# A GRU kernel on one core: the weight loads, from 32-partition pieces on two queues to four-piece 128-partition loads on one

## The chip, the cores and the metric
The kernel runs on one core of a Trainium2 chip. The metric is the device time of one execution in microseconds (us). A profiled execution gives the trace from which all rows here come.

## What is computed
A gated recurrent unit runs over T = 512 steps for a batch of 32 with 512 features, is conditioned on one vector per batch entry, and its states are added to the input:

```python
vz = video @ C_z + b_z        # the same for vr, vh
xz = einsum('btd,de->bte', seq, W_z)   # the same for xr, xh
z = sigmoid(xz[t] + h @ U_z + vz)
r = sigmoid(xr[t] + h @ U_r + vr)
hh = tanh(xh[t] + (r * h) @ U + vh)
h = (1 - z) * h + z * hh
out[:, t] = x[:, t] + h
```

All of it is float32. There are nine weight matrices of 512 x 512 (three W, three U, three C), 1 MB each.

## The kernel before
A tile of 128 partitions holds four groups of 32 (J = 4). A state (32 x 512) is kept as 128 x 128: partition 32*j + b holds features 128*j to 128*j + 127 of batch entry b. A weight tile is `[128, Q = 4, 512]`: partition 32*j + s and slice q hold the weight's row 128*j + 32*q + s, because the stationary operands are turned in 32 x 32 blocks.

Each engine has a program of its own, and semaphores order them. SP (SyncE) issues loads and stores in a fixed order: W_r, W_z, the first block of x (`x_nat[0]`, eight steps), W_h, the conditioning vector, U_z, U_r, the three biases, C_r, C_z, C_h, U_h, then the x blocks 1 to 3, and after that one block of x and one of output for each eight steps. ScalarE (ACT) has a DMA queue of its own and issues half of every weight load. A weight load is four DMAs of 256 KB, one for each group of 32 partitions; `BY_QUEUE` gives groups 0 and 2 to SP and groups 1 and 3 to ACT. Each DMA adds 16 to the weight's semaphore, and every user waits for 64 (`16 * J` or `16 * Q`, both 64).

Ahead of the recurrence stands a prologue. VectorE (DVE) finds the largest element of W and U (L529), scales are made from them, and W, U_z and U_r are split into high and low float16 parts (ACT L407, DVE L546). TensorE (PE) multiplies the conditioning vector by the three C matrices (L255, called from L332) once each has landed (L331). DVE makes `base` of them (L561, L564) and then, in program order, the low parts of U_r and U_z (`rest_of_w(3)`, L589, and `rest_of_w(4)`, L684). PE projects three steps of x (L276); the third projection (L351) follows a sum (L350) for which ACT must have read x block 1 (L452 to L454). PE then waits for U_h (L354) and enters the loop `step` (L356), whose first matmul (L303) waits for the first state. DVE and PE are in hardware loops from there to the end. `cond_nat` (L160), `bias` (L164) and the store of the very last step (L179) are the three kinds of DMA that cover 128 partitions by a pattern of 4 x 32 rows of the memory side.

Of the kernel before, what the change touches and what calls it, by code (L numbers as in the profile page):

```python
# [5 lines left out]
def conditioned_gru_residual_kernel(nc, x, cond, W_z, U_z, C_z, b_z, W_r, U_r, C_r, b_r, W_h, U_h, C_h, b_h, out):  # L6
# [10 lines left out]
    J = P // B  # L17
    Q = P // B
    N = E // J
    G = 3  # L20
    R, Z, C = 0, 1, 2
# [11 lines left out]
    GROUPS = Q * len(PARTS)  # L33
    BEFORE_C = 3
    PE_SLOT, DVE_SLOT = 0, 8
    BY_QUEUE = {nc.sync.engine: (0, 2), nc.scalar.engine: (1, 3)}
    POW = 14
    LEAST = 2.0 ** -60
    SETS = T // SET
# [14 lines left out]
    with ctx:  # L54
        def sb(name, shape, dt=f32):
            return ctx.enter_context(nc.sbuf_tensor(name, shape, dt))

        def sem(name):
            return ctx.enter_context(nc.semaphore(name))

        u = sb("u", [P, G, Q, E])
        w_stage = sb("w_stage", [P, G, Q, E])
# [5 lines left out]
        c_w = sb("c_w", [P, G, Q, E])  # L68
# [32 lines left out]
        s_c_in, s_w_in, s_u_in = ([sem(f"{n}{g}") for g in range(G)] for n in ("s_c_in", "s_w_in", "s_u_in"))  # L101
# [35 lines left out]
        def part(j):  # L137
            return slice(B * j, B * (j + 1))
# [1 line left out]
        def cols(c):  # L140
            return slice(N * c, N * (c + 1))

        def load_weights(queue, tile, source, done):
            rows = source.rearrange("(j q s) e -> j s q e", j=J, q=Q)
            for p in BY_QUEUE[queue.engine]:
                queue.dma_start(tile[part(p)], rows[p]).then_inc(done, 16)  # L146

        block = ctx.enter_context(nc.Block())

        @block.sync  # L150
        def _(sp):
            def load_x(n, j):
                for p in range(J):
                    sp.dma_start(x_nat[j][part(p)], x_rows[n, p]).then_inc(x_in[j], 16)  # L154

            load_weights(sp, w_stage[:, R], W_r, s_w_in[R])
            load_weights(sp, w_stage[:, Z], W_z, s_w_in[Z])
            load_x(0, 0)
            load_weights(sp, w_stage[:, C], W_h, s_w_in[C])
            sp.dma_start(cond_nat[:], cond.rearrange("b (j e) -> j b e", j=J)).then_inc(s_cond_in, 16)  # L160
            load_weights(sp, u[:, Z], U_z, s_u_in[Z])
            load_weights(sp, u[:, R], U_r, s_u_in[R])
            for g, b in enumerate((b_r, b_z, b_h)):
                sp.dma_start(bias[:, g], b.rearrange("(j e) -> j e", j=J).unsqueeze(1).to_broadcast([J, B, N])).then_inc(s_bias_in, 16)  # L164
            for g, c in enumerate((C_r, C_z, C_h)):
                load_weights(sp, c_w[:, g], c, s_c_in[g])
            load_weights(sp, u[:, C], U_h, s_u_in[C])
            for n in range(1, BUFS):
                load_x(n, n)

            def block_of_steps(i, j, last):
                n = i * BODY + j
                if last and j == BODY - 1:
                    sp.wait_ge(out_ready, T - 1)
                    for p in range(J):
                        sp.dma_start(out_rows[n, p][:, 0:BLOCK - 1], result[j % OUTS][part(p), 0:BLOCK - 1])\
                            .then_inc(result_out[j % OUTS], 16)
                    sp.wait_ge(out_ready, T)
                    sp.dma_start(out_rows[n][:, :, BLOCK - 1], result[j % OUTS][:, BLOCK - 1]).then_inc(result_out[j % OUTS], 16)  # L179
                    return  # L180
                sp.wait_ge(out_ready, BLOCK * (n + 1) if last else sp.snap(BLOCK * n + BLOCK))
                if not (last and j >= BODY - BUFS):
                    load_x(n + BUFS, j % BUFS)
                for p in range(J):
                    sp.dma_start(out_rows[n, p], result[j % OUTS][part(p)]).then_inc(result_out[j % OUTS], 16)

            with nc.Fori(0, PASSES - 1, engines=[sp.engine], hint_back_edge=True) as i:
                for j in range(BODY):
                    block_of_steps(i, j, False)
            for j in range(BODY):  # L190
                block_of_steps(PASSES - 1, j, True)
            for n in range(OUTS):
                sp.wait_ge(result_out[n], 16 * J * (T // BLOCK // OUTS) + (16 if n == OUTS - 1 else 0))
# [183 lines left out]
        def _(act):  # L377
# [3 lines left out]
            def sum_x(m, c):  # L381
                nc.scalar.activation(x_abs[:], set_of(m), ACT.Abs, accum_out=x_sum[:, c:c + 1]).then_inc(x_summed, 1)
# [5 lines left out]
                nc.scalar.activation(x_parts[m % 2][:, :, 0], set_of(m), ACT.Copy, scale=x_up[m % 2][:])\  # L388
                    .then_inc(x_hi_ready, 1)

            load_weights(act, w_stage[:, R], W_r, s_w_in[R])
            load_weights(act, w_stage[:, Z], W_z, s_w_in[Z])
            load_weights(act, w_stage[:, C], W_h, s_w_in[C])
            load_weights(act, u[:, Z], U_z, s_u_in[Z])
            load_weights(act, u[:, R], U_r, s_u_in[R])
            act.wait_ge(x_in[0], 16 * J)
            sum_x(0, 1)
            act.wait_ge(x_summed, 1)
            sum_x(1, 2)
            for g, c in enumerate((C_r, C_z, C_h)):  # L400
                load_weights(act, c_w[:, g], c, s_c_in[g])
            load_weights(act, u[:, C], U_h, s_u_in[C])

            def high_w(g):
                k = SCALE_OF[g]
                act.wait_ge(s_w_up, k + 1)
                nc.scalar.activation(split_of(g, 0), stage_of(g), ACT.Copy, scale=w_up[:, k:k + 1]).then_inc(s_w_hi, 1)  # L407
# [309 lines left out]
```

## Time and profile before

| | before |
|---|---|
| median of 3 runs | 2240.12 us (2239.37 to 2241.65) |
| the profiled execution's own time | 2239.37 us |
| its span in the trace | 2237.5 us |
| PE busy, share of the span | 2183.8 us, 98% |
| granted TensorE clock, mean | 0.999 |
| prologue: from the span's start to the loop's first matmul | 63.11 us |

The span is the time from the first to the last instruction; the profiled execution's time is 1.9 us longer than it. "L276" is line 276 of the kernel. An issue is the instruction that hands a DMA to a queue; landing is when its data has arrived. "q1" is SP's DMA queue and "q10" is ACT's. The "DMA share" is the mean busy share of the core's 16 DMA engines; packets of different queues, and neighbouring packets of one, overlap a little, so that it can read above 1.

### The profile page before, as it was taken

What the parts mean: (1) busy time and instruction counts of PE and PEld (TensorE: products, weight loads), DVE (VectorE), ACT (ScalarE), POOL (GpSimd) and SP (SyncE); (2) the same over time, 40 slices, a digit from 0 to 9 for tenths busy, and PEclk for the clock granted to TensorE, in tenths of its full rate; (3) what the DMA queues carried; (4) which work ended last, traced back from release to release, by engine and by line L of the source; (5) the groups of instructions that cost most, each with busy time, mean ns of one, the idle gap of its engine ahead of it and who ended that gap; (6) DMA issues with size and microseconds to landing.
All of it is one profiled execution on the core that took longest, in us unless ns stands there. A gap on an engine that the chain in (4) does not pass through costs nothing.

```text
span 2237.5 us, 238869 instructions
## 1 busy us (share of the span) xinstructions
PE 2183.8 (98%) x107827; PEld 1799.2 (80%) x107827; DVE 1752.1 (78%) x8225; ACT 1326.1 (59%) x4623; POOL 689.0 (31%) x1546
## 2 busy tenths in 40 slices
PE   1899999999999999999999999999999999999999
PEld 1788888888888888888888888888888888888888
DVE  4677877777777777787777778778777777877876
ACT  3456666665666666666666566566666656656664
POOL 0233333333333333333333333333333333333332
PEclk9999999999999999999999999999999999999999
DMA  9101101101101101111011011011011011011000
GB/s 209 24 19 38 38 19 38 38 19 38 38 19 38 38 19 38 32 26 38 25 33 38 19 38 38 19 38 38 19 38 38 19 38 38 19 39 36 22 19 19
DMA packets 145137, 78.20 MB, mean 35 GB/s; under 512 B 8788, under 2 KB 140372, under 8 KB 144980
## 3 DMA queue, kind: packets, MB, share of 16 engines
q1 hardware_dynamic: 142388, 72.12, 13.4%
q10 hardware_dynamic: 2592, 4.72, 1.0%
q14 instruction: 149, 1.22, 0.2%
q8 instruction: 8, 0.13, 0.0%
HBM read 43.25 MB, written 33.55 MB: 34 GB/s over the span
## 4 chain that ended last, share of the span: by engine, by line
PE 97%; SPq 1%; DMA 1%; issue 0%; DVE 0%; ACT 0%; DVEq 0%
PE p_bank L276 45%; PE c_bank L266 21%; PE banks L303 16%; PE banks L312 15%; SPq L146 1%; DMA c_w<-in_L_cond_C_dram 1%; SPq L164 0%; PE p_bank L285 0%; DVE uz_lo L546 0%; DVE ur_lo L546 0%; SPq L154 0%; PE c_bank L255 0%; SPq L160 0%; DVE reset L637 0%; DVE h_lo L611 0%
## 5 line engine op out<-in xcount | busy, mean ns | idle before, releaser
L276 PE MATMUL p_bank<-w_hi,x_t 128*32 128x384 f16 x16480 | 1185.8, 326 | 0.0
L276 PE MATMUL p_bank<-w_lo,x_t 128*32 128x384 f16 x8240 | 702.4, 326 | 0.0
L276 PEld LDWEIGHTS p_bank<-w_hi,x_t 128*32 128x32 f16 x16480 | 461.6, 97 | 156.1 <-issue 0.8
L266 PEld LDWEIGHTS c_bank<-u,reset_t 128*32 128x32 f32 x32768 | 488.0, 110 | 91.0 <-DVE reset_t L639 72.1
L266 PE MATMUL c_bank<-u,reset_t 128*32 128x64 f32 x32768 | 550.3, 219 | 2.2 <-issue 2.2
L237 POOL TENSOR_TENSOR result<-x_nat,state 128x128 f32<-128x128 f32 x512 | 233.9, 457 | 996.6 <-DVE h_lo L611 994.9
L432 ACT ACTIVATE gate_r<-banks,gates_down 128x64 f32<-128x64 f32 x1024 | 265.6, 310 | 352.0 <-PE banks L303 339.0
L441 ACT ACTIVATE gate_c<-c_bank 128x64 f32<-128x64 f32 x1024 | 228.3, 223 | 295.3 <-PE c_bank L266 295.2
L223 POOL TENSOR_TENSOR kept<-keep,state 128x128 f32<-128x128 f32 x512 | 237.0, 463 | 518.8 <-ACT keep L435 518.8
L637 DVE TENSOR_TENSOR reset<-gate_r,state 128x64 f32<-128x64 f32 x1024 | 208.7, 204 | 203.4 <-ACT gate_r L432 196.1
L428 ACT ACTIVATE h_hi<-h_t 128x64 f16<-128x64 f32 x1024 | 260.7, 255 | 151.2 <-DVE h_t L669 84.1
L303 PE MATMUL banks<-ur_hi,h_hi 128*32 128x128 f16 x8192 | 298.5, 219 | 4.4 <-ACT h_hi L428 4.4
L303 PE MATMUL banks<-ur_hi,h_lo 128*32 128x128 f16 x8192 | 300.6, 222 | 0.0
L303 PE MATMUL banks<-ur_lo,h_hi 128*32 128x128 f16 x8192 | 298.3, 219 | 0.2 <-issue 0.2
L611 DVE SCALAR_TENSOR_TENSOR h_lo<-h_t,h_hi 128x64 f16<-128x64 f32 x1024 | 230.9, 226 | 81.6 <-ACT h_hi L428 80.8
L639 DVE STREAM_TRANSPOSE reset_t<-reset 128x64 f32<-128x64 f32 x1024 | 251.3, 245 | 35.4
L661 DVE TENSOR_TENSOR taken<-gate_c,gate_z 128x64 f32<-128x64 f32 x1024 | 226.5, 221 | 66.2 <-ACT gate_c L441 34.4
L276 PEld LDWEIGHTS p_bank<-w_lo,x_t 128*32 128x32 f16 x8240 | 230.3, 97 | 50.6
L669 DVE STREAM_TRANSPOSE h_t<-state 128x64 f32<-128x64 f32 x1024 | 247.2, 241 | 17.7
L210 POOL TENSOR_TENSOR x_parts<-x_whole,x_parts 128x128 f16<-128x128 f32 (+1 forms) x509 | 237.5, 467 | 27.7 <-ACT x_parts L388 27.7
L518 DVE SCALAR_TENSOR_TENSOR banks<-p_bank,x_down,base 128x256 f32<-128x256 f32 x512 | 236.5, 462 | 3.0 <-issue 3.0
L435 ACT ACTIVATE keep<-banks,gates_minus 128x128 f32<-128x128 f32 x512 | 188.0, 367 | 78.9 <-PE banks L312 77.7
(68 smaller groups left out, 2747.5 us busy)
## 6 DMA issues: line engine op xcount, KB each, us to landing
x_nat<-in_x_dram SPq DMA_DIRECT2D x256, 128.0 KB, 3.1
out_dram<-result SPq DMA_DIRECT2D x252, 128.0 KB, 2.7
w_stage<-in_L_cond_W_r_dram SPq DMA_DIRECT2D x2, 256.0 KB, 4.9
w_stage<-in_L_cond_W_r_dram ACTq DMA_DIRECT2D x2, 256.0 KB, 5.3
w_stage<-in_L_cond_W_z_dram SPq DMA_DIRECT2D x2, 256.0 KB, 8.8
w_stage<-in_L_cond_W_z_dram ACTq DMA_DIRECT2D x2, 256.0 KB, 9.2
w_stage<-in_L_cond_W_dram ACTq DMA_DIRECT2D x2, 256.0 KB, 11.4
u<-in_L_cond_U_z_dram ACTq DMA_DIRECT2D x2, 256.0 KB, 13.2
```

Of the source, the lines that this page charges most:

```text
L210: return nc.gpsimd.tensor_tensor(x_parts[k][:, part_of, 1], x_whole[k][:, part_of], x_parts[k][:, part_of, 0], ALU.subtract)
L223: nc.gpsimd.tensor_tensor(kept[:], keep[:], state[:, (tt - 1) % SLOTS], ALU.mult).then_inc(kept_ready, 1)
L237: nc.gpsimd.tensor_tensor(result[o][:, t], x_nat[j % BUFS][:, t], state[:, tt % SLOTS], ALU.add)\
L266: last = nc.tensor.matmul(c_bank[part(j), a, 0:N // HALVES], reset_t[:, part(q)], u[:, C, q, half_cols(j, a)], start=False, stop=q == Q - ...
L276: last = nc.tensor.matmul(p_bank[k][part(j), 0:G * N], x_t[:, c, part(q), a], w[b][:, :, q, cols(j)], start=f == 0, stop=f == GROUPS - 1, ...
L303: last = nc.tensor.matmul(out[part(j)], (h_hi, h_lo)[a][:, part(q)], ur[b][:, q, cols(j)], start=False, stop=n == len(passes) - 1 and q == ...
L312: last = nc.tensor.matmul(out[part(j)], (h_hi, h_lo)[a][:, part(q)], uz[b][:, q, cols(j)], start=False, stop=q == Q - 1, skip_group_check= ...
L428: nc.scalar.activation(h_hi[:, half(a)], h_t[:, half(a)], ACT.Copy, scale=2.0 ** POW)\
L432: nc.scalar.activation(gate_r[:, half(a)], banks[k][:, R, half(a)], ACT.Sigmoid, scale=gates_down[:])\
L518: V.scalar_tensor_tensor(banks[k][:, :, 0:N], p_bank[k][:, 0:GATES * N].rearrange("p (g n) -> p g n", g=GATES), x_down[d][:, W_GATES:W_GAT ...
L639: V.transpose(reset_t[:, half(a)], reset[:, half(a)]).then_inc(reset_t_ready, 1)
L669: V.transpose(h_t[:, half(a)], new[:, half(a)]).then_inc(h_t_ready, 1)
```

## The change
All weight loads move to SP, and their shape changes. Where four DMAs each filled one group of 32 partitions with four 2 KB rows per partition, four DMAs now each fill one slice q of all 128 partitions, one 2 KB row per partition, from four runs of 32 rows in memory. The bytes, their places in the tile, the number of DMAs for each weight (four of 256 KB) and the counts that the users wait for stay the same. ACT issues no DMA any more, and the order on SP stays as it was.

```diff
-    BY_QUEUE = {nc.sync.engine: (0, 2), nc.scalar.engine: (1, 3)}
...
-        def load_weights(queue, tile, source, done):
-            rows = source.rearrange("(j q s) e -> j s q e", j=J, q=Q)
-            for p in BY_QUEUE[queue.engine]:
-                queue.dma_start(tile[part(p)], rows[p]).then_inc(done, 16)
...
+            def load_weights(tile, source, done):
+                rows = source.rearrange("(j q s) e -> q j s e", j=J, q=Q)
+                for q in range(Q):
+                    sp.dma_start(tile[:, q], rows[q]).then_inc(done, 16)
...
-            load_weights(sp, w_stage[:, R], W_r, s_w_in[R])
-            load_weights(sp, w_stage[:, Z], W_z, s_w_in[Z])
+            load_weights(w_stage[:, R], W_r, s_w_in[R])
+            load_weights(w_stage[:, Z], W_z, s_w_in[Z])
             load_x(0, 0)
-            load_weights(sp, w_stage[:, C], W_h, s_w_in[C])
+            load_weights(w_stage[:, C], W_h, s_w_in[C])
             sp.dma_start(cond_nat[:], cond.rearrange("b (j e) -> j b e", j=J)).then_inc(s_cond_in, 16)
-            load_weights(sp, u[:, Z], U_z, s_u_in[Z])
-            load_weights(sp, u[:, R], U_r, s_u_in[R])
+            load_weights(u[:, Z], U_z, s_u_in[Z])
+            load_weights(u[:, R], U_r, s_u_in[R])
             for g, b in enumerate((b_r, b_z, b_h)):
                 sp.dma_start(bias[:, g], b.rearrange("(j e) -> j e", j=J).unsqueeze(1).to_broadcast([J, B, N])).then_inc(s_bias_in, 16)
             for g, c in enumerate((C_r, C_z, C_h)):
-                load_weights(sp, c_w[:, g], c, s_c_in[g])
-            load_weights(sp, u[:, C], U_h, s_u_in[C])
+                load_weights(c_w[:, g], c, s_c_in[g])
+            load_weights(u[:, C], U_h, s_u_in[C])
...
-            load_weights(act, w_stage[:, R], W_r, s_w_in[R])
-            load_weights(act, w_stage[:, Z], W_z, s_w_in[Z])
-            load_weights(act, w_stage[:, C], W_h, s_w_in[C])
-            load_weights(act, u[:, Z], U_z, s_u_in[Z])
-            load_weights(act, u[:, R], U_r, s_u_in[R])
...
-            for g, c in enumerate((C_r, C_z, C_h)):
-                load_weights(act, c_w[:, g], c, s_c_in[g])
-            load_weights(act, u[:, C], U_h, s_u_in[C])
```

## Rows read from the trace of the kernel before
**Rows 1.** The page: busy time of PE, and the chain that ended last.
```profile
PE 2183.8 (98%) x107827; PEld 1799.2 (80%) x107827; DVE 1752.1 (78%) x8225; ACT 1326.1 (59%) x4623; POOL 689.0 (31%) x1546
...
PE 97%; SPq 1%; DMA 1%; issue 0%; DVE 0%; ACT 0%; DVEq 0%
```
**Rows 2.** The chain in order of time, prologue: start us, us, what.
```profile
0.73 0.41 SPq L146
...
35.14 15.12 DMA c_w<-in_L_cond_C_dram
...
50.30 1.12 PE c_bank L255 x32
...
54.93 2.25 DVE uz_lo L546
57.18 3.23 issue
...
62.80 0.27 ACT h_hi L428
...
63.11 1.04 PE banks L303 x48
```
**Rows 3.** Busy by windows; the last columns are PE clock, DMA share, GB/s.
```profile
0.00:2.00 2.00, 0.00 (x0) 0.00 (x0) 0.00 (x0) 0.00 (x0) 1.46 (x9) 1.00 0.08 26
2.00:4.00 2.00, 0.00 (x0) 0.00 (x0) 0.00 (x0) 0.00 (x0) 0.85 (x4) 1.00 1.00 251
...
36.00:50.00 14.00, 3.79 (x64) 2.89 (x64) 5.95 (x11) 5.31 (x6) 0.00 (x0) 1.00 1.11 217
```
**Rows 4.** Busy by windows, around the last step's store (L179).
```profile
2232.00:2232.50 0.50, 0.50 (x20) 0.35 (x12) 0.44 (x3) 0.00 (x0) 0.00 (x0) 1.00 1.03 278
...
2234.80:2235.00 0.20, 0.20 (x24) 0.20 (x20) 0.00 (x0) 0.00 (x0) 0.00 (x0) 1.00 0.24 61
...
2235.20:2235.40 0.20, 0.20 (x29) 0.20 (x21) 0.00 (x0) 0.00 (x0) 0.00 (x0) 1.00 0.28 84
2235.10:2235.20 0.10, 0.10 (x24) 0.10 (x16) 0.00 (x0) 0.00 (x0) 0.00 (x0) 1.00 0.30 92
```
**Rows 5.** Bias loads by tile: SP's issues, and the wait of DVE L557.
```profile
L164 SPq DMA_DIRECT2D bias<-in_L_cond_b_r_dram x1: 895/895/895, 16.3 to 16.3; - x1
L164 SPq DMA_DIRECT2D bias<-in_L_cond_b_z_dram x1: 2872/2872/2872, 17.2 to 17.2; - x1
L164 SPq DMA_DIRECT2D bias<-in_L_cond_b_dram x1: 3867/3867/3867, 20.1 to 20.1; - x1
L557 DVE TENSOR_SCALAR bias<-bias,gates_up x1: 352/352/352, 43.6 to 43.6; 128x256 f32<-128x256 f32 x1
```
**Rows 6.** DMA queues from 28 to 34 us: packets, MB, share of 16 engines.
```profile
q10 hardware_dynamic: 680, 1.24, 99.3%
q1 hardware_dynamic: 129, 0.08, 9.5%
```
**Rows 7.** Busy by windows, the first 0.3 us in which packets move.
```profile
1.70:2.00 0.30, 0.00 (x0) 0.00 (x0) 0.00 (x0) 0.00 (x0) 0.30 (x3) 1.00 0.52 171
```
**Rows 8.** The timeline around the loop's start.
```profile
55.64 0.66 ACT L382 ACTIVATE x_abs<-x_nat 128x512 bf16<-128x512 f32 x1
...
58.38 0.37 PE L276 MATMUL p_bank<-w_hi,x_t 128*32 128x384 f16 x4
63.11 0.30 PE L303 MATMUL banks<-ur_hi,h_hi 128*32 128x128 f16 x8 [4.36 <-ACT h_hi L428]
```
**Rows 9.** L154 and out_dram by source and tile: issue to landing.
```profile
DMA to landing us min/median/max: 2.6/3.1/17.0
...
DMA to landing us min/median/max: 2.1/2.7/3.5
```
**Rows 10.** Waits of the prologue: waiter, releaser, us in total, times, longest.
```profile
ACT x_abs L382 <- DMA x_nat<-in_x_dram: 14.3, 1, 14.3
```

## The prediction

> **What bounds the kernel now.** I read the page first: PE is busy for 98% of the span and carries 97% of the chain that ended last [rows 1]. So whatever a change to the loads does, it does it in the prologue, or not at all. No weight is loaded after it. The chain in order of time shows what the prologue waits for: SP's issues, then 15.12 us for C_h, which lands at 50.25 us, then the last conditioning product, `base`, the low parts of U_r and U_z, 3.23 us of loop entry on DVE and the first state; the loop's first matmul stands at 63.11 us [rows 2]. From there to the end of the span are 2174.4 us, which the change leaves alone. The windows show that the DMA engines are saturated over nearly all of that prologue: share about 1.1 and 217 to 251 GB/s from 2 to 50 us [rows 3]. The prologue is bound by the loads. The question is then at what rate the nine weights (36 DMAs of 262,144 bytes, 9.44 MB) arrive in their new shape.
>
> **How many engines a DMA of the new shape uses.** The weights now go through a pattern whose outer dimension in memory is 4 (four runs of 32 rows) and whose tile side is 128 partitions. Three kinds of DMA in the old trace have that shape. The cleanest is the last step's store, alone on the queues: while it runs, the DMA share is 0.24 to 0.30 at 61 to 92 GB/s, where the stores just ahead of it, of the 32-partition shape, reach 1.03 and 278 GB/s [rows 4]. Since 16 saturated engines read about 1.1 [rows 3], 0.28 is four engines of 16. The biases say the same. They are only 64 KB each, yet SP stands 2.87 and 3.87 us in issuing the second and third, and DVE gets to scale them only at 43.6 us, though the last was issued by 24 us [rows 5]; from 28 to 34 us SP's queue moves 0.08 MB, although 256 KB DMAs stand behind the biases in it, while ACT's queue moves 1.24 MB over all engines [rows 6]. A few engines are the neck of SP's queue there, and SP's own issue is held up behind them. So I take it that each new weight DMA runs on four engines, the same four each time, and twelve stand idle.
>
> The Trainium skill's page DMA: Bandwidth & Descriptors (section on why a DMA increments its semaphore by 16) has the rule: a DMA is spread over the largest number of engines up to 16 that divides the slowest dimension of both sides. For 4 and 128 that is 4, and for the old 32 it is 16; the store's share of 0.28 agrees.
>
> **At what rate four engines load.** From below: with all 16 busy each engine moves 217/16 = 13.6 GB/s [rows 3], so four would give 54 GB/s. But that is a limit of the crowd, not of an engine: in the last store four engines move 84 to 92 GB/s, 21 to 23 GB/s each [rows 4], and in the first 0.3 us, with half the engines busy, 171 GB/s at a share of 0.52 is 20.6 GB/s for each busy engine, or 82 GB/s for four [rows 7]. The store has packets of 512 B; at 23 GB/s one takes 22 ns, and four of them 89 ns. A packet of 2 KB should take no longer than that, and less if part of the 22 ns is paid per packet. I choose 85 ns, which is 96 GB/s, with 82 and 104 GB/s as the ends of my own range and 54 GB/s as a rival. The four engines have 9.44 MB / 2 KB / 4 = 1152 packets each: 1152 x 85 ns = 97.9 us (90.7 at 104 GB/s, 115 at 82 GB/s).
>
> The same page's table of specifications gives about 27 GiB/s for one engine; by that figure the estimate would be 9.44 MB / 116 GB/s = 81 us.
>
> **The sum.** x block 1 stands behind all weights in SP's order. Its landing is made of: packets start at about 1.8 us (the share is 0.08 in the first 2 us [rows 3]); 97.9 us of weights; the other bytes ahead of it on the same four engines, x blocks 0 and 1 (2 x 512 KB over 16 engines, 66 KB each) and the conditioning vector and biases (4 x 64 KB over four engines, 66 KB each), 131 KB at 23 GB/s = 5.7 us, taken as 7; and the tail from last byte to semaphore, for which I take 1.5 of the shortest 2.1 to 2.6 us from issue to landing [rows 9]. That is 108.2 us. U_h lands some 1.5 us before, and C_h a further 10.9 us before, at about 96.
>
> What is late next: ACT may only then sum block 1, PE totals it and projects the third step. In the old trace ACT's sum starts at 55.64 and PE's last projection ends at 58.38 + 0.37 us [rows 8], 3.1 us later; with the wake-up, 3.2. Then PE enters its loop. What entry costs PE is not visible: between 58.75 and 63.11 it waited for the state [rows 8], so it is 0 to 4.4 us; DVE's own entry took 3.23 [rows 2]. I take 2, near the middle. The loop's first matmul comes at 108.2 + 3.2 + 2 = 113.4 us. The other path, from C_h through DVE, took 12.5 us from landing to h_hi at 62.80 [rows 2]: 96 + 12.5 = 108.5, so it hides behind the first; if it did not, the cost would be the difference, under 1 us.
>
> 113.4 - 63.1 = 50.3 us later. Added to the profiled execution's own 2239.37 us that gives 2289.7, say 2290 us. The median of the runs shown is 0.75 us above that execution, well inside what I can resolve.
>
> **Edits costed at nothing.** ACT loses 18 issues; it stood waiting 14.3 us for x block 0 behind the first ten of them [rows 10], so the saved time becomes wait. The 18 issues added to SP stand in front of a queue that is full anyway: an issue with nothing ahead of it took 0.41 us [rows 2], and four engines need 2.7 us for 256 KB; without that cover 18 x 0.41 = 7.4 us would be on the path. x blocks 2 and 3 follow block 1 by 1.4 us each, and block 2 is first summed in step 4, some 17 us into the loop. In the loop the x loads and stores keep shape and queue, and I take nothing for it.
>
> **Rivals.**
> The engines do not speed up when fewer run (54 GB/s). Then the weights take 9.44 MB / 54 = 175 us instead of 98, and the time is 2290 + 77 = 2367 us. For it: every long stretch of 2 KB packets in the trace runs at that pace [rows 3]. Against: rows 4 and 7. Chance 7%.
>
> The faster side: the new weight DMAs do use 16 engines, now over 128 partitions. Then the bytes up to C_h's landing in the one queue, 9.44 + 0.52 + 0.26 MB less U_h's 1.05, are 9.2 MB, at 217 GB/s 42.3 us after 1.8: C_h lands near 44 to 45 instead of 50.25 us, and the DVE path brings the loop 6 us forward, to 2233 us. At the 278 GB/s of the best half microsecond [rows 4] the loads would be 15 us earlier; I count 11 of them, as the splits on DVE follow at their own pace: 2228. It decides above 9.2 MB / (50.25 - 1.8) us = 190 GB/s. For it: tile side has 128 partitions and each row is a full 2 KB as before. Against: the 4 x 32 shape of the store, on a 128-partition tile too [rows 4]. Chance 8%.
> The Trainium skill speaks for this rival: its DMA page, in the rules for kernel authors, advises one 128-partition transfer in place of transfers to partition halves. No row here shows such a load with a slowest dimension of 16 or more.
>
> No change: the C_h and x1 landings stay within 4 us of the old ones (eight engines at 23 GB/s would carry 184 GB/s). No row shows such a spread. Chance 3%.
>
> **How the numbers follow.** My forecast (four engines, 82 to 104 GB/s) has 82%: first matmul between 102.4 us (90.7 + 1.8 + 5.7 + 1 + 3.2) and 135 us (115 + 1.8 + 9 + 2 + 3.2 + 4.4), so 2279 to 2312 us by the sum. To hold 8 in 10 over all cases the range takes in a little more of both neighbours: 2274 to 2325. A measurement of this kernel tells no change from 0.2%, 4.5 us. Slower by more than that: 82 + 7, 89%. Faster by more: 8%. Within: 3%.
>
> **What would show it.** In the profile after: a DMA share of 0.25 to 0.3 and 82 to 104 GB/s from 2 us until after 100 us; W_r landing near 14 us (DVE L529) and C_h near 96; PE L255 waiting some 10 us for each of C_z and C_h; ACT L382 waiting for x block 1 at about 108; the loop's first L303 at 110 to 117; the loop's length unchanged at 2174 us. A share near 1 in the prologue would prove the four engines wrong; a share of 0.28 at 55 GB/s the rate; a loop longer by more than 3 us would mean that something in steady state that I left out has moved.

## The result: 50 us slower, nearly all of it in the prologue

| | before | changed |
|---|---|---|
| median | 2240.29 us (4 runs) | 2290.64 us (4 runs, 2290.14 to 2291.11) |
| ratio, 95% interval | 1 | 1.0224 (1.0206 to 1.0242) |
| span of the profiled execution | 2237.5 us | 2289.4 us |
| the loop's first matmul, from the span's start | 63.11 us | 113.81 us |
| from there to the end of the span | 2174.4 us | 2175.6 us |

The forecast was 2290 us, with a range of 2274 to 2325. The loop's first matmul moved by 50.7 us, and the rest of the program by 1.2 us. In the code after the change L302 is what was L303, L254 was L255, L381 was L382, L275 was L276, and SP's weight loads stand on L153.

The windows of the changed kernel answer to [rows 3]; the last columns are again granted clock of PE, DMA share and GB/s:

```profile
0.00:4.00 4.00, 0.00 (x0) 0.00 (x0) 0.00 (x0) 1.28 (x1) 2.31 (x13) 1.00 0.12 28
4.00:8.00 4.00, 0.00 (x0) 0.00 (x0) 0.00 (x0) 0.00 (x0) 0.00 (x0) 1.00 0.26 99
...
52.00:56.00 4.00, 0.00 (x0) 0.00 (x0) 0.00 (x0) 0.00 (x0) 0.00 (x0) 1.00 0.26 101
...
88.00:92.00 4.00, 0.00 (x0) 0.00 (x0) 0.00 (x0) 0.00 (x0) 0.00 (x0) 1.00 0.26 98
```

A share of 0.26 instead of 1.1: of 16 DMA engines four work. The packets say so too: from 64 to 92 us, where weights alone are loaded, never fewer than four are under way at once, in 82% of the time exactly four, in the rest five or six, as neighbouring packets overlap a little. The four engines move 98 to 102 GB/s, 25 GB/s each, where 16 moved 217 GB/s together, 13.6 each. The timeline shows the users of the weights stepping along behind them (start us, us, engine, line, then in brackets the idle time before and what ended it):

```profile
72.70 1.94 PE L254 MATMUL banks<-c_w,cond_t 128*32 128x128 f32 x32 [10.27 <-DMA c_w<-in_L_cond_C_r_dram]
83.31 1.93 PE L254 MATMUL banks<-c_w,cond_t 128*32 128x128 f32 x32 [8.67 <-DMA c_w<-in_L_cond_C_z_dram]
94.00 1.94 PE L254 MATMUL c_bank<-c_w,cond_t 128*32 128x128 f32 x32 [8.76 <-DMA c_w<-in_L_cond_C_dram]
...
109.05 0.63 ACT L381 ACTIVATE x_abs<-x_nat 128x512 bf16<-128x512 f32 x1 [7.72 <-DMA x_nat<-in_x_dram]
...
109.92 0.29 PE L284 MATMUL p_bank<-x_sum,row_sum 128*32 128x1 f32 x8 [8.67 <-ACT x_abs L381]
...
113.81 0.47 PE L302 MATMUL banks<-ur_hi,h_hi 128*32 128x128 f16 x8
```

C_r to C_z to C_h: one weight each 10.65 us, 1.049 MB / 10.65 us = 98.5 GB/s. And the chain in order of time, which in [rows 2] ended its loads with C_h, now ends them with x block 1, followed by ACT's sum, PE's total and PE's projection:

```profile
98.70 10.33 DMA x_nat<-in_x_dram
109.03 0.02 issue
109.05 0.73 ACT x_abs L381 x2
109.78 0.14 issue
109.92 0.29 PE p_bank L284 x8
110.21 3.86 PE p_bank L275 x48
114.07 1.26 PE banks L302 x48
```

### The profile page after: what moved, and what is told of

Same layout as the page of the kernel before. It is cut to its first block, busy times and chain, and to the rows that moved or that the text cites. A ratio compares the mean times of both kernels' runs of the same rounds, so it can differ in the third digit from the quotient of the medians.

```text
span 2289.4 us, 238869 instructions
## 1 busy us (share of the span) xinstructions
PE 2185.6 (95%) x107827; PEld 1801.9 (79%) x107827; DVE 1751.5 (77%) x8225; ACT 1325.9 (58%) x4623; POOL 689.5 (30%) x1546
## 4 chain that ended last, share of the span: by engine, by line
PE 95%; SPq 4%; DMA 0%; issue 0%; ACT 0%
PE p_bank L275 44%; PE c_bank L265 20%; PE banks L302 16%; PE banks L311 15%; SPq L153 3%; SPq L148 1%; DMA x_nat<-in_x_dram 0%; SPq L163 0%; PE p_bank L284 0%; SPq L159 0%; ACT x_abs L381 0%
## 5 line engine op out<-in xcount | busy, mean ns | idle before, releaser
L275 PE MATMUL p_bank<-w_hi,x_t 128*32 128x384 f16 x16480 | 1187.8, 326 | 0.0
L275 PE MATMUL p_bank<-w_lo,x_t 128*32 128x384 f16 x8240 | 703.8, 326 | 0.0
L275 PEld LDWEIGHTS p_bank<-w_hi,x_t 128*32 128x32 f16 x16480 | 462.9, 97 | 157.5 <-issue 2.6
L302 PE MATMUL banks<-ur_hi,h_lo 128*32 128x128 f16 x8192 | 301.2, 222 | 0.9 <-issue 0.9
L302 PE MATMUL banks<-ur_lo,h_hi 128*32 128x128 f16 x8192 | 299.1, 219 | 0.8 <-issue 0.8
L302 PE MATMUL banks<-ur_hi,h_hi 128*32 128x128 f16 x8192 | 299.1, 219 | 0.0
L275 PEld LDWEIGHTS p_bank<-w_lo,x_t 128*32 128x32 f16 x8240 | 230.9, 97 | 50.8 <-issue 0.2
```

The lines of the kernel that those rows point to most:

```text
L275: last = nc.tensor.matmul(p_bank[k][part(j), 0:G * N], x_t[:, c, part(q), a], w[b][:, :, q, cols(j)], start=f == 0, stop=f == GROUPS - 1, ...
L302: last = nc.tensor.matmul(out[part(j)], (h_hi, h_lo)[a][:, part(q)], ur[b][:, q, cols(j)], start=False, stop=n == len(passes) - 1 and q == ...
```

## The experiments

Theory A says that a DMA uses as many engines as its outer dimension allows, four for the new shape, and that the loss is the time of the bytes on them. Its rivals blame the single queue, or the 128-partition tile side, or say that it does not matter which bytes come late. The first two runs take the change apart.

**pieces_one_queue**: one queue, old shape. The diff is against the changed kernel.

```diff
-                rows = source.rearrange("(j q s) e -> q j s e", j=J, q=Q)
-                for q in range(Q):
-                    sp.dma_start(tile[:, q], rows[q]).then_inc(done, 16)
+                rows = source.rearrange("(j q s) e -> j s q e", j=J, q=Q)
+                for p in range(J):
+                    sp.dma_start(tile[part(p)], rows[p]).then_inc(done, 16)
```

> Half of the change alone: all weight loads on SP, but in the old shape, four DMAs that each fill 32 partitions. Theory A (the shape puts a DMA on four engines, the queue is innocent): 16 engines again, a DMA share near 1.1 and about 217 GB/s; C_h, which stands ahead of U_h's second half in one queue, lands near 45 us instead of 50.25, the loop's first matmul near 57 us, time 2234 us, 6 under the kernel before. Theory B (a single queue cannot keep 16 engines busy, whatever the shape): the loss stays, about 2290 us. Theory C (both matter): between them.

Measured: 2244.47 us (11 runs), ratio 1.0016 (1.0006 to 1.0025) to before. The single queue is not the cause of the 50 us. But the forecast of 6 us under the kernel before was wrong: it came out 4 us over. A window and two rows of the timeline of this run:

```profile
24.00:28.00 4.00, 0.00 (x0) 0.00 (x0) 2.20 (x4) 4.00 (x5) 1.28 (x1) 1.00 1.07 223
```

```profile
51.30 1.93 PE L254 MATMUL c_bank<-c_w,cond_t 128*32 128x128 f32 x32 [2.87 <-DMA c_w<-in_L_cond_C_dram]
66.84 0.41 PE L302 MATMUL banks<-ur_hi,h_hi 128*32 128x128 f16 x8 [5.10 <-ACT h_hi L418]
```

All engines work at 223 GB/s, yet C_h is there only at 51.3 us, 6 us after the forecast; the run one_queue_spread below says why. The forecast missed in two more places. From the product of C_h to the loop's first matmul 15.5 us passed, where it allowed 12 (12.8 in the kernel before, [rows 2]). And PE, which had waited 5.10 us for the first state, went through its first steps at half the clock (the row below); the rest of the span took 2177.5 us instead of 2174.4:

```profile
67.00:68.00 1.00, 1.00 (x47) 1.00 (x42) 0.60 (x4) 0.17 (x1) 0.42 (x1) 0.50 0.00 0
```

**slices_two_queues**: new shape, two queues. The diff is against the kernel before.

```diff
-            rows = source.rearrange("(j q s) e -> j s q e", j=J, q=Q)
-            for p in BY_QUEUE[queue.engine]:
-                queue.dma_start(tile[part(p)], rows[p]).then_inc(done, 16)
+            rows = source.rearrange("(j q s) e -> q j s e", j=J, q=Q)
+            for q in BY_QUEUE[queue.engine]:
+                queue.dma_start(tile[:, q], rows[q]).then_inc(done, 16)
```

> The other half alone: the new shape (one slice q of all 128 partitions for each DMA), but two of the four DMAs on SP and two on ACT, as before. Theory A: both queues feed the same four engines, so the prologue shows a DMA share of 0.26 to 0.3 and about 100 GB/s with one queue or two; first matmul near 113 us, time 2286 to 2293 us. Theory B: with two queues the rate comes back, share near 1, 2240 us.

Measured: 2292.39 us, ratio 1.0235 (1.0219 to 1.0250). Its windows:

```profile
40.00:44.00 4.00, 0.00 (x0) 0.00 (x0) 1.26 (x1) 0.00 (x0) 0.00 (x0) 1.00 0.27 99
```

Two queues full of these DMAs give the share and the rate of one. The shape alone carries the loss.

**runs8, runs16, runs2**: the number of runs of rows in a DMA's source, with a = 8, 16 and 2 against the changed kernel's 4. These three load other rows of each weight than the reference uses, so only their time counts.

```diff
-                rows = source.rearrange("(j q s) e -> q j s e", j=J, q=Q)
+                rows = source.rearrange("(a q r) e -> q a r e", a=8, q=Q)
```

> The changed kernel, but each weight DMA reads eight runs of 16 rows instead of four runs of 32; the bytes, packets and DMAs are the same, the rows land in other partitions than they should, so the result is another one and only the time is of use. Theory A (as many engines as the outer dimension says): eight engines at 25 GB/s, 200 GB/s, share about 0.5, weights in 47 us, x block 1 near 59 us, first matmul near 63 us, time 2237 to 2243 us. Theory B (filling 128 partitions, or one queue, is what costs): unchanged, 2290 us.

> As the run with eight runs of rows, but 16 runs of 8 rows, again a load of other rows and of use for its time alone. Theory A: 16 engines. If the 217 GB/s of the old prologue are a limit of the memory side, C_h lands near 45 us and the time is 2234 us; if they came from writing only 32 partitions at a time, the rate goes well above 217 GB/s, towards 16 x 25 = 400 GB/s, and the prologue's own work sets a time of 2222 to 2230 us. Theory B: 2290 us.

> The changed kernel, but each weight DMA reads two runs of 64 rows instead of four of 32 (other rows than it should, of use for its time alone). Theory A: two engines, share 0.13, 50 GB/s, the weights take 189 us instead of 95; time 2290.6 + 94 = 2385 us (2375 to 2395). Theory B (four engines are the least, or it is the 128-partition side that counts): 2290 us.

| runs in the source | DMA share, weights alone | GB/s | time, us | ratio to before |
|---|---|---|---|---|
| 2 | 0.13 | 49 to 51 | 2384.41 | 1.0639 (1.0620 to 1.0659) |
| 4 (the change) | 0.26 to 0.27 | 98 to 102 | 2290.64 | 1.0224 (1.0206 to 1.0242) |
| 8 | 0.53 | 200 | 2247.07 | 1.0031 (1.0019 to 1.0043) |
| 16 | 1.05 to 1.08 (0.87 from 4 to 8 us) | 254 to 292 | 2233.40 | 0.9968 (0.9956 to 0.9980) |

Windows of runs2, of runs8 and of runs16. The two long ones of runs2 hold x block 0 and the small DMAs as well; the short one holds weights alone:

```profile
24.00:28.00 4.00, 0.00 (x0) 0.00 (x0) 2.27 (x1) 0.00 (x0) 0.00 (x0) 1.00 0.13 51
20.00:100.00 80.00, 0.94 (x40) 0.83 (x40) 11.56 (x21) 9.88 (x11) 1.27 (x1) 1.00 0.15 56
100.00:180.00 80.00, 6.85 (x119) 4.99 (x123) 12.57 (x21) 5.78 (x6) 0.00 (x0) 1.00 0.14 51
```

```profile
24.00:28.00 4.00, 0.56 (x24) 0.50 (x24) 3.10 (x7) 0.69 (x1) 0.00 (x0) 1.00 0.53 201
```

```profile
20.00:24.00 4.00, 0.56 (x24) 0.50 (x24) 3.49 (x12) 1.62 (x2) 0.00 (x0) 1.00 1.06 292
...
28.00:32.00 4.00, 0.39 (x16) 0.34 (x16) 3.90 (x7) 0.57 (x1) 0.00 (x0) 1.00 1.08 254
```

Up to eight runs, share and rate follow the outer dimension at 25 GB/s for each engine; at 16 a common limit shows, at a higher level than with pieces of 32 partitions (223 GB/s in pieces_one_queue). The 128-partition tile side, which has not changed over the four rows, is not what costs. runs2 was forecast at 2385 us and came at 2384.4. runs16 came at 2233.4 us, the time of its first branch (2234 us), but at a rate between its two branches, above 217 and well under 400 GB/s. runs8 came at 2247 us, over its range of 2237 to 2243: x block 1 was read at 64.59 us instead of 59. At 200 GB/s the weights alone would have been done by 2.9 + 47.2 = 50.1 us. The other 14.5 us went to the x blocks, whose price the next run shows to have been set too low, and to the small DMAs: the rate was 138 to 197 GB/s from 8 to 20 us, with x block 0, and 168 to 172 from 32 to 40 us, with the biases. No run takes the two apart at eight engines.

**slices_x1_early**: the order on the four engines.

```diff
+            load_x(1, 1)
             for g, c in enumerate((C_r, C_z, C_h)):
                 load_weights(c_w[:, g], c, s_c_in[g])
             load_weights(u[:, C], U_h, s_u_in[C])
-            for n in range(1, BUFS):
+            for n in range(2, BUFS):
```

> The changed kernel with one move: x block 1 is loaded ahead of the C matrices instead of behind U_h. Theory A (in the changed kernel the loop's start hangs on the last of the loads that PE's prologue needs, x block 1, and the 4.8 us of sum, total and projection behind it): now U_h lands last, near 109 us, with nothing but the loop's entry behind it, and the path from C_h through VectorE becomes the longer one, ending 1.4 us later than in the changed kernel; first matmul near 110 us instead of 113.8, time 2287 us. Theory B (the start hangs on the bytes alone, whatever their order, or on the C_h path): 2290 to 2292 us.

Measured: 2290.53 us, as the changed kernel. The time agrees with theory B, the trace with half of theory A. Its timeline:

```profile
97.95 1.93 PE L255 MATMUL c_bank<-c_w,cond_t 128*32 128x128 f32 x32 [8.76 <-DMA c_w<-in_L_cond_C_dram]
...
112.43 0.64 ACT L419 ACTIVATE h_hi<-h_t 128x64 f16<-128x64 f32 x2 [5.53 <-DVE h_t L660]
...
112.74 0.41 PE L303 MATMUL banks<-ur_hi,h_hi 128*32 128x128 f16 x8 [4.64 <-ACT h_hi L419]
```

The first matmul no longer waits for x block 1 but for the first state, on the path from C_h through VectorE. That path became later by 3.95 us (97.95 for 94.00), not by the 1.4 us that the prediction charges for a block of x on the four engines, so that the first matmul gained only 1.1 us, and the time nothing that can be measured. What an x block costs in this queue is 4 us, by this one profile.

**before_spread and before_spread_order**: the same effect looked for in the kernel before, whose conditioning vector and biases have the 4 x 32 shape too. before_spread:

```diff
-            sp.dma_start(cond_nat[:], cond.rearrange("b (j e) -> j b e", j=J)).then_inc(s_cond_in, 16)
+            for p in range(J):
+                sp.dma_start(cond_nat[part(p)], cond[:, cols(p)]).then_inc(s_cond_in, 16)
...
-                sp.dma_start(bias[:, g], b.rearrange("(j e) -> j e", j=J).unsqueeze(1).to_broadcast([J, B, N])).then_inc(s_bias_in, 16)
+                for p in range(J):
+                    sp.dma_start(bias[part(p), g], b.rearrange("(j e) -> j e", j=J)[p:p + 1].to_broadcast([B, N])).then_inc(s_bias_in, 16)
```

with VectorE waiting for `16 * J` and `16 * G * J`. before_spread_order adds to it:

```diff
-            bases()
             rest_of_w(3)
+            bases()
```

> The kernel before, with the conditioning vector and the biases each loaded by four DMAs of 32 partitions instead of one DMA of the 4 x 32 shape. Theory A: those 256 KB no longer weigh on four engines alone; at 13.6 GB/s for each engine in the crowd the 66 KB that each of the four carried extra are 4.8 us, C_h and x block 1 land 3 to 5 us sooner, time 2236 us. Theory B (the four engines' extra load hides behind the other twelve): no change, 2240 us.

> The run before_spread, and VectorE makes the low part of U_r ahead of the bases, so that its 2.3 us no longer stand behind the last conditioning product. Theory A (the path from C_h through VectorE sets the start once the loads are shorter): a further 2 us, time 2234 us. Theory B (x block 1 sets it): as before_spread.

Measured: 2235.28 us (10 runs), ratio 0.9977 (0.9967 to 0.9986), and 2236.10 us, ratio 0.9978 (0.9968 to 0.9988). 256 KB of 11.8 MB, put on 16 engines instead of four, give 5 to 6 us. Timeline of before_spread, to hold against 50.30 us in [rows 2]:

```profile
43.75 1.94 PE L257 MATMUL c_bank<-c_w,cond_t 128*32 128x128 f32 x32 [2.07 <-DMA c_w<-in_L_cond_C_dram]
56.83 0.30 PE L305 MATMUL banks<-ur_hi,h_hi 128*32 128x128 f16 x8 [2.12 <-ACT h_hi L430]
```

C_h's product starts 6.5 us sooner, more than the 4.8 us of the four engines' share: the rest goes with a higher rate of the other loads (last section). The reordering adds nothing that can be measured. Timelines of before_spread and of before_spread_order, VectorE at the first seed (L520) and at its first loop instruction (L639):

```profile
49.86 0.49 DVE L520 SCALAR_TENSOR_TENSOR banks<-p_bank,x_down,base 128x256 f32<-128x256 f32 x1 [1.56 <-PE p_bank L278]
54.36 0.23 DVE L639 TENSOR_TENSOR reset<-gate_r,state 128x64 f32<-128x64 f32 x1 [1.23 <-issue]
```

```profile
49.26 0.49 DVE L520 SCALAR_TENSOR_TENSOR banks<-p_bank,x_down,base 128x256 f32<-128x256 f32 x1 [2.75 <-PE p_bank L278]
55.13 0.23 DVE L639 TENSOR_TENSOR reset<-gate_r,state 128x64 f32<-128x64 f32 x1 [2.60 <-issue]
```

Of the 2.3 us taken off VectorE's path behind C_h, 1.2 became a longer wait for PE's projection (2.75 instead of 1.56 us), a wait that theory A had left out, and 0.5 went into a C_h that came later (44.21 for 43.75 us); the seed came 0.6 us sooner, and the loop's entry took that back in this profile. before_spread and before_spread_order, which cannot be told apart, are the fastest of the kernels here that compute the reference.

**one_queue_spread, slices_spread**: the same edit on pieces_one_queue and on the changed kernel.

> The run pieces_one_queue, with the conditioning vector and the biases also in pieces of 32 partitions, so that every DMA ahead of C_h uses 16 engines. That run came out 4 us over the kernel before where 6 under had been forecast: C_h landed at 51.3 us instead of 45. Theory A (the 66 KB extra on four engines were left out of that forecast; at 13.6 GB/s they are 4.8 us, and they hold up the landing of all that follows in the one queue): C_h lands near 46 us, time 2236 to 2239 us. Theory B (one queue is slower than two): C_h stays at 51 us, time 2244 us.

> The changed kernel with the conditioning vector and the biases in pieces of 32 partitions. Theory A (time is what the four busiest engines carry): they carry 16 KB of these 256 KB each instead of 66 KB; 49 KB at 25 GB/s are 2.0 us; time 2288 to 2289 us. Theory B (the four engines' bytes are not what counts): 2290.6 us.

one_queue_spread: 2238.19 us (11 runs), ratio 0.9991 (0.9982 to 1.0000), 6 us under pieces_one_queue. Its timeline:

```profile
45.91 1.93 PE L256 MATMUL c_bank<-c_w,cond_t 128*32 128x128 f32 x32 [3.19 <-DMA c_w<-in_L_cond_C_dram]
```

C_h at 45.9 instead of 51.3 us, as theory A has it: four small DMAs on four engines delay everything behind them. With 16 engines at work one queue is still a little slower than two: before_spread had C_h at 43.75 us and 2235.3 us in all. slices_spread is inconclusive in its time, 2290.86 us with four runs from 2287.65 to 2292.12. In its profile C_h is there at 92.40 us instead of 94.00 and the first matmul at 112.18 instead of 113.81, 1.6 us where 2.0 were expected.

**slices_last_four**: a part of the bytes only.

```diff
+            def load_pieces(tile, source, done):
+                rows = source.rearrange("(j q s) e -> j s q e", j=J, q=Q)
+                for p in range(J):
+                    sp.dma_start(tile[part(p)], rows[p]).then_inc(done, 16)
...
-            load_weights(w_stage[:, R], W_r, s_w_in[R])
+            load_pieces(w_stage[:, R], W_r, s_w_in[R])
...
```

and in the same way W_z, W_h, U_z and U_r.

> The change on four of the nine weights alone: C_r, C_z, C_h and U_h in the new shape, the five before them in the old shape, all on SP. Theory A (loss = bytes in the new shape at 100 GB/s instead of 217): the first five land by about 33 us, 4.19 MB more take 42 us, x block 1 lands near 80 us, first matmul near 85 us, time 2260 to 2264 us. Theory B (the start hangs on the early weights, which feed VectorE's splits): under 2245 us.

Measured: 2263.37 us, ratio 1.0102 (1.0086 to 1.0117). Its timeline:

```profile
80.40 0.63 ACT L385 ACTIVATE x_abs<-x_nat 128x512 bf16<-128x512 f32 x1 [7.74 <-DMA x_nat<-in_x_dram]
...
85.16 0.47 PE L306 MATMUL banks<-ur_hi,h_hi 128*32 128x128 f16 x8
```

x block 1 near 80 and the first matmul near 85 us had been expected. Four ninths of the bytes cost 23 us (four ninths of 50.4 are 22.4), so the loss goes by the bytes; theory B, that the weights loaded first set the start, is refuted.

## Why the prediction was right, and which of its terms were off

**The number of engines**: right. A share of 0.26 to 0.27 in the windows that hold weights alone, against the 0.28 read from the last step's store [rows 4]; slices_two_queues, runs2 and runs8 show that it is the outer dimension that sets it. The Trainium skill has the rule on its page DMA: Bandwidth & Descriptors, section Why a DMA increments its semaphore by 16 and not by 1: a DMA gets the largest number of engines up to 16 that divides the slowest dimension of both sides. All four counts agree with it: shares of 0.13, 0.26, 0.53 and 1.07 for 2, 4, 8 and 16.

**The rate of four engines**: right, with 85 ns for each packet a little slow. 10.65 us for a weight's 128 packets per engine are 83 ns, 98.5 GB/s; nine weights take 95.9 us instead of 97.9. The 81 us of the estimate beside the sum would have been 15 us too short. That an engine goes from 13.6 to 25 GB/s when twelve others stand idle was read rightly from the store's 21 to 23 GB/s.

**The start** was taken as 1.8 us; the first window holds 28 GB/s over 4 us, at the steady 99 GB/s the work of 1.1 us, so the stream runs as if it began at 2.9.

**The other bytes ahead of x block 1**: mis-sized, and with it the finer times. 7 us were put down for two x blocks and the 256 KB of conditioning vector and biases. An x block costs 4 us there (slices_x1_early), the 256 KB cost 1.6 more than they would on 16 engines (slices_spread). From 2.9 + 95.9 = 98.8 to 109.05 us are 10.2 us, where the sum had 7 + 1.5.

**The landing of x block 1**: 108.2 forecast, 109.05 measured. The three errors above, +1.1, -2.0 and +1.7 us, nearly cancel, and so do the two in the next term. That the forecast lies within 1 us of the measured time is luck; that it lies well inside its range is not.

**The tail behind it**: 5.2 us forecast, 4.8 measured, but made of other parts. PE's loop entry was put at 2 us, with no row behind it but a range of 0 to 4.4, and is not to be seen: the first L302 follows the last L275 at once. The projection took 3.86 us instead of some 2.1, because PE ran at a granted clock of 0.50, the 1.2 GHz level. It had stood idle from 101.3 to 109.9 us for x block 1, and the clock fell at 105 us. The forecast has no term for this. Windows of the changed kernel:

```profile
104.00:105.00 1.00, 0.00 (x0) 0.00 (x0) 0.00 (x0) 0.00 (x0) 0.00 (x0) 0.97 0.53 134
105.00:106.00 1.00, 0.00 (x0) 0.00 (x0) 0.00 (x0) 0.00 (x0) 0.00 (x0) 0.50 0.57 150
...
114.00:115.00 1.00, 1.00 (x49) 1.00 (x44) 0.16 (x1) 0.00 (x0) 0.00 (x0) 0.50 0.00 0
115.00:116.00 1.00, 1.00 (x71) 0.96 (x63) 0.24 (x2) 0.52 (x2) 0.00 (x0) 0.91 0.00 0
```

**The path from C_h hides behind it**: right in the changed kernel (its first state was turned at 108.8 us, 5 us ahead of PE). Its end was forecast at 108.5 us, again by two errors that cancel: C_h was there at 94.0 us instead of 96, and the path behind it took some 15 us instead of 12.5, with a slower product (1.94 instead of 1.12 us), a wait of 0.90 us for PE's projection and a longer idle time at the loop's entry (3.79 us instead of 3.46). slices_x1_early, where this path ended last, showed how little it has to spare.

**The loop keeps its length**: 2175.6 against 2174.4 us.

**The rival on the faster side** was rightly improbable for this change, and its price rested on a mistake. It let all 9.2 MB flow over 16 engines and forgot the 256 KB that only four carry. pieces_one_queue, built to that sum, gave 2244.5 us and C_h at 51.3; one_queue_spread, without the forgotten term, gave C_h at 45.9 us and 2238, still 5 us over the rival's 2233: C_h came 1 to 2 us after the rival's 44 to 45, and 15.5 us passed from its product to the first matmul, where the rival kept the 12.8 of the kernel before. runs16 is the nearest to that rival: 16 engines over 128 partitions, 254 to 292 GB/s and 2233.4 us. So a load of that form is faster than the kernel before, if only for its time, since runs16 loads other rows; this layout, four runs of 32 rows for each slice, is not of that form.

## What to carry to other kernels

When a DMA's access pattern is rewritten, look at the outer dimension of both of its sides before anything else: an outer 4 on the memory side left 12 of 16 DMA engines idle here, although the tile side had all 128 partitions and the bytes, the packets and the number of DMAs had stayed the same. A single DMA of that kind already in the kernel, a store or a bias load, shows the share and the rate to expect. Small DMAs of such a shape in a queue full of large ones cost more than their bytes: 256 KB were worth 5 to 6 us here beside loads on all 16 engines, and 1.6 us beside loads that used only the same four.

## What the runs showed of the hardware that was not expected

With 16 engines at work the rate is not the same for every shape. One queue of pieces of 32 partitions moved 199 to 227 GB/s in the 4 us windows from 4 to 44 us (one_queue_spread). DMAs that write all 128 partitions at 16 engines moved up to 292 (runs16). Two queues of pieces, each with large DMAs for another group of partitions, moved 222 to 265 GB/s in the same windows of before_spread, most of it late, and 211 to 241 in the kernel before. Windows of before_spread:

```profile
16.00:20.00 4.00, 0.00 (x0) 0.00 (x0) 0.21 (x2) 0.00 (x0) 0.00 (x0) 1.00 1.14 244
40.00:44.00 4.00, 1.93 (x40) 1.38 (x36) 2.29 (x8) 1.27 (x4) 0.00 (x0) 1.00 1.06 260
```

The window of 40 to 44 us stands at 208 GB/s in one_queue_spread. This would fit a limit set by the number of partitions written at a time, but it is not shown: no run varied that alone.

The entry into the hardware loop on VectorE is not a fixed price: it was 3.23 us in the chain of the kernel before [rows 2], and its first loop instruction followed an idle stretch with no releaser of 1.23 us in before_spread, of 2.60 us in before_spread_order, whose loop is the same, and of 4.21 us in pieces_one_queue, each in one profiled execution. What sets it is open. With changes of 2 us in a prologue this alone can hide them.
